# Masked attention and a graph layer on one core: the tile's turn, projection and output addition one head later, and all four mask chunks landed ahead

**Trace summary.** How to read it: one execution, slowest core, us unless ns; L and a number is a source line. 1 busy time by engine, 2 the same in 40 slices (tenths; PEclk the granted TensorE clock), 3 DMA queues, 4 the chain that set the end, 5 groups by cost and what they waited for, 6 DMA issues and landing times.

```text
span 2955.6 us, 81790 instructions
## 1 busy us (share of the span) xinstructions
PE 2862.6 (97%) x27656; PEld 2094.1 (71%) x27656; DVE 2285.8 (77%) x4839; ACT 2288.4 (77%) x3970; POOL 1491.1 (50%) x904
## 2 busy tenths in 40 slices
PE   8989999999999999999999999999999999989999
PEld 4447777777777777777777777777777777745555
DVE  2358888888888888888888888888888888845555
ACT  3248888888888888888888888888888888845654
POOL 0016666666666666666666666666666666600000
PEclk9999999999999999999999999999999999999999
DMA  5628777777777777777777777777777777655674
GB/s 194 150 50 149 142 147 148 148 150 149 150 151 152 151 152 152 152 152 152 151 150 150 150 152 152 150 153 153 153 153 153 153 153 153 124 172 204 252 265 156
DMA packets 1206276, 460.88 MB, mean 156 GB/s; under 512 B 1161936, under 2 KB 1183696, under 8 KB 1200080
## 3 DMA queue, kind: packets, MB, share of 16 engines
q1 hardware_dynamic: 1206224, 460.23, 71.0%
HBM read 166.46 MB, written 16.78 MB: 62 GB/s over the span
## 4 chain that ended last, share of the span: by engine, by line
PE 79%; DMA 6%; SPq 6%; issue 3%; DVE 3%; POOL 2%; ACT 1%; DVEq 0%; POOLq 0%; ACTq 0%
PE banks L533 24%; PE banks L564 12%; PE banks L553 12%; PE banks L573 12%; PE banks L699 7%; DMA crossT<-prob 4%; PE banks L508 4%; SPq L280 3%; PE banks L688 2%; PE banks L590 2%; PE banks L667 2%; DMA addmask<-in_adj_dram 2%; SPq L313 2%; PE banks L517 1%; DVE probT L964 1%
## 5 line engine op out<-in xcount | busy, mean ns | idle before, releaser
L952 DVE CUSTOM_DVE_ANT_0 prob<-banks,addmask 128x1024 f32<-128x1024 f32 x1024 | 1242.0, 1219 | 235.4 <-PE banks L533 139.3
L756 ACT ACTIVATE prob<-prob,neg_max 128x1024 f32<-128x1024 f32 x1024 | 1168.3, 1152 | 19.1 <-DVE neg_max L959 19.1
L454 POOL TENSOR_TENSOR prob<-prob,flank 128x1024 f16<-128x1024 f32 x512 | 1095.7, 2143 | 138.8 <-ACT flank L763 103.1
L964 DVE TENSOR_TENSOR probT<-banks,probT 128x512 f16<-128x512 f32 x1024 | 676.4, 681 | 33.3 <-ACT probT L768 33.3
L448 POOL CAST flank<-prob 128x1024 f16<-128x1024 f32 x256 | 265.6, 1037 | 852.5 <-ACT prob L756 846.4
L564 PEld LDWEIGHTS banks<-vstack,probT 128*128 128x128 f16 x8192 | 510.7, 98 | 177.7 <-DVE probT L964 53.7
L564 PE MATMUL banks<-vstack,probT 128*128 128x128 f16 x8192 | 583.4, 219 | 49.7 <-DVE probT L964 49.5
L533 PE MATMUL banks<-kstack,q_hi 128*128 128x512 f16 x2048 | 611.2, 380 | 11.6 <-DVE chunk_max L952 5.4
L533 PE MATMUL banks<-kstack,q_lo 128*128 128x512 f16 x2048 | 610.7, 380 | 0.0
L768 ACT ACTIVATE probT<-banks 128x512 f16<-128x512 f32 x1024 | 554.9, 596 | 33.4 <-PE banks L553 1.0
L573 PEld LDWEIGHTS banks<-vstack,crossT 128*128 128x128 f16 x8192 | 498.9, 98 | 72.3 <-DMA crossT<-prob 11.4
(11 more groups left out here) (81 smaller groups left out, 1643.0 us busy)
## 6 DMA issues: line engine op xcount, KB each, us to landing
flank<-in_adj_dram SPq DMA_DIRECT2D x96, 512.0 KB, 4.2
addmask<-in_adj_dram SPq DMA_DIRECT2D x16, 2048.0 KB, 7.7
flank<-in_adj_dram SPq DMA_DIRECT2D x16, 2048.0 KB, 9.5
addmask<-in_adj_dram SPq DMA_DIRECT2D x32, 512.0 KB, 4.5
q_planes<-vstack SPq DMA_DIRECT2D x8, 1024.0 KB, 5.8
q_hi<-q_planes SPq DMA_DIRECT2D x128, 64.0 KB, 2.4
q_lo<-q_planes SPq DMA_DIRECT2D x128, 64.0 KB, 2.4
kstack<-vstack SPq DMA_DIRECT2D x16, 512.0 KB, 8.2
```

The lines of the kernel that those rows point to most:

```text
L454: pool.tensor_tensor(low_plane(h, i), prob[:, h % 2, first:first + CHUNK], high_plane[:, i, :], ALU.subtract).then_inc(plane_low_ready[i], 1)
L756: act.activation(cols, cols, ACT.Exp, bias=neg_max[:, h % 2:h % 2 + 1], accum_out=chunk_sum[:, h % 2, c:c + 1]).then_inc(exp_ready, 1)
L952: dve.tensor_tensor_reduce(prob[:, h % 2, cols], score_ps[c % 2].rearrange("p b n -> p (b n)"), addmask[:, cols], 1.0, LOWEST, ALU.add, AL ...
L964: dve.tensor_tensor(probT[:, s % NPT, :, 1, :], bank_of(s).rearrange("p (b q) -> p b q", b=BS), probT[:, s % NPT, :, 0, :], ALU.subtract). ...
```

**Starting point.**

| what | value |
|---|---|
| time, median of 3 runs | 2957.73 us (2957.07 to 2964.36) |
| the profiled execution: time, span | 2957.38 us, 2955.6 us |
| TensorE matmul busy over the span | 2862.6 us (97%) |
| VectorE, ScalarE, GpSimd busy | 2285.8 us (77%), 2288.4 us (77%), 1491.1 us (50%) |
| 400 to 2400 us: TensorE, VectorE, GpSimd busy | 1952.87, 1699.18, 1246.27 us |
| granted TensorE clock, 400 to 2400 us | 1.00 |
| chain that ended last, by engine | PE 79%, DMA 6%, SPq 6%, issue 3%, DVE 3%, POOL 2% |

**Reference program.**

```python
# layer 1: attention masked by adj
adj1 = jnp.maximum(adj, eye)
q, k, v = (einsum('nd,hdk->hnk', x, W) for W in (Wqs, Wks, Wvs))
scores = einsum('hqk,hmk->hqm', q, k) * 64 ** -0.5
scores = scores + 0.01 * eye - 1e16 * (1.0 - adj1)
att = softmax(scores, axis=-1)
x = layernorm(x + einsum('hqm,hmk,hko->qo', att, v, Wo))
# layer 2: mean over neighbours
adj_norm = adj / (adj.sum(axis=1, keepdims=True) + 1e-5)
out = relu((adj_norm @ x) @ W_neigh.T + b_neigh + x @ W_self.T + b_self)
x = layernorm(x + out)
```

**Patch.** Turning `att` moves from the middle of slot (t, 0) to behind the third score chunk of that slot; its copy by ScalarE, the projection and the output addition move into slot (t, 1), and the statistics, the store and the load of the next x rows move one slot later with them. In slot 1 the addition stands between masking chunks 2 and 3. Chunk 0 of the adjacency now lands in the first third of `flank` a tile ahead; chunk 3 lands in that same third, once GpSimd has written the mask's chunk 0 from it, so within the slots 5 and 6 of the tile. GpSimd writes the mask's chunk 0 between its two subtractions in slot 5, and chunk 3 between them in slot 6. TensorE's wait for the load of Wo moves from ahead of the first slot to ahead of the second tile.

```diff
--- before.py
+++ after.py
@@ -261,10 +261,11 @@
             sp.dma_start(y_tile[:, :], x_rows[0]).then_inc(xtile_loaded, 16)
 
             def load_piece(t, c):
-                to = addmask[:, 0:CHUNK] if c == 0 else landing[:, c - 1, :]
-                sp.dma_start(to, adj_rows[t][:, c * CHUNK:(c + 1) * CHUNK]).then_inc(piece_loaded[c], 16)
+                sp.dma_start(landing[:, c % 3, :], adj_rows[t][:, c * CHUNK:(c + 1) * CHUNK]).then_inc(piece_loaded[c], 16)
 
             for c in range(NC):
+                if c == 3:
+                    sp.wait_ge(mask_ready, 1)
                 load_piece(0, c)
             for j in range(PAIRS):
                 sp.wait_ge(kv_lo, (j + 1) * NS)
@@ -300,10 +301,10 @@
 
             def next_piece(t, c):
 
-                if c == 0:
-                    wait_apart(sp, masked_ready, (t * H - 1) * NC + 1)
+                if c == 3:
+                    wait_apart(sp, mask_ready, t * NC + 1)
                 else:
-                    wait_apart(sp, mask_ready, (t - 1) * NC + c + 1)
+                    wait_apart(sp, mask_ready, (t - 1) * NC + (4 if c == 0 else c + 1))
                 load_piece(t, c)
 
             def cross_high(g, i):
@@ -334,21 +335,21 @@
                 g2, _, _ = head(t, h, 2)
                 in_tiles = later(t, 0)
                 more = in_tiles and (not isinstance(t, int) or t + 1 < T)
-                if h == 5 and more:
-                    next_piece(t + 1, 0)
                 if live(g1):
                     cross_low(g1, h1, 1)
                     cross_high(g1, 0)
                     cross_low(g1, h1, 0)
+                if h == 5 and more:
+                    next_piece(t + 1, 3)
                 if h == 7 and in_tiles and (not isinstance(t, int) or t + 2 < T):
-                    next_piece(t + 2, 1)
+                    next_piece(t + 2, 0)
                 if h == 0 and more:
+                    next_piece(t + 1, 1)
+                if h == 1 and more:
                     next_piece(t + 1, 2)
-                if h == 1 and more:
-                    next_piece(t + 1, 3)
-                if h == 2 and later(t, 1):
+                if h == 3 and later(t, 1):
                     store_tile(t - 1)
-                if h == 3 and later(t, 1):
+                if h == 4 and later(t, 1):
                     next_x(t - 1)
                 if h == 4 and more:
                     next_q(t, 0)
@@ -357,7 +358,7 @@
                 if live(g2):
                     cross_high(g2, 1)
 
-            next_piece(1, 1)
+            next_piece(1, 0)
             for h in (H - 2, H - 1):
                 slot(-1, h)
             for h in range(H):
@@ -435,11 +436,10 @@
 
             def write_mask(t, c):
                 wait_apart(pool, piece_loaded[c], 16 * t + 16)
-                if later(t, 1) and c > 0:
+                if later(t, 1):
                     wait_apart(pool, masked_ready, (t * H - 1) * NC + c + 1)
                 cols = slice(c * CHUNK, (c + 1) * CHUNK)
-                pool.tensor_scalar(addmask[:, cols], addmask[:, cols] if c == 0 else landing[:, c - 1, :],
-                                   -1.0, MASK_VAL, ALU.add, ALU.mult).then_inc(mask_ready, 1)
+                pool.tensor_scalar(addmask[:, cols], landing[:, c % 3, :], -1.0, MASK_VAL, ALU.add, ALU.mult).then_inc(mask_ready, 1)
 
             def plane_high(g, h):
                 wait_apart(pool, exp_ready, g * NC + EXP_COUNT[3])
@@ -462,13 +462,14 @@
                 more = later(t, 0) and (not isinstance(t, int) or t + 1 < T)
                 if live(g1):
                     plane_high(g1, h1)
+                    plane_low(g1, h1, 1)
+                if h == 5 and more:
+                    write_mask(t + 1, 0)
                 if h == 6 and more:
                     write_mask(t + 1, 3)
                 if live(g1):
-                    plane_low(g1, h1, 1)
                     plane_low(g1, h1, 0)
                 if h == 5 and more:
-                    write_mask(t + 1, 0)
                     write_mask(t + 1, 1)
                     write_mask(t + 1, 2)
 
@@ -546,7 +547,7 @@
                     pe.wait_ge(lo_ready, g * NPE)
                 elif s == 1 and h == 1 and later(t, 1):
                     pe.wait_ge(attT_ready, t)
-                elif s == 2 and h == 1 and later(t, 1):
+                elif s == 2 and h == 2 and later(t, 1):
                     pe.wait_ge(y_added, t)
                 for b in range(BS):
                     m = s * BS + b
@@ -584,8 +585,8 @@
 
             def project(t):
                 pe.wait_ge(attT_ready, t + 1)
-                if live((t + 1) * H):
-                    pe.wait_ge(lo_ready, (t + 1) * H * NPE + 3)
+                if live((t + 1) * H + 1):
+                    pe.wait_ge(lo_ready, ((t + 1) * H + 1) * NPE + 3)
                 for j in range(H // 2):
                     mm = pe.matmul(bank_of(2)[:, 0:D], attT[:, j * P:(j + 1) * P], wo[:, j, :],
                                    start=(j == 0), stop=(j == H // 2 - 1))
@@ -595,7 +596,7 @@
                 gb, hb, _ = head(t, h, -1)
                 g, _, _ = head(t, h, 0)
                 g2, h2, t2 = head(t, h, 2)
-                tile_done = h == 0 and later(t, 1)
+                tile_before = later(t, 1)
                 if live(gb):
                     values(gb, hb, 2)
                 if live(g):
@@ -609,32 +610,33 @@
                     values(g, h, 0)
                     turn(g, h, t, 3)
                     cross_values(g, h, 1)
-                if tile_done:
-                    turn_att(t - 1)
                 if live(g):
                     values(g, h, 1)
                 if live(g2):
                     scores(g2, h2, t2, 2)
-                if tile_done:
-                    project(t - 1)
+                if h == 0 and tile_before:
+                    turn_att(t - 1)
                 if live(g):
                     cross_values(g, h, 0)
                 if live(g2):
                     scores(g2, h2, t2, 3)
+                if h == 1 and tile_before:
+                    project(t - 1)
                 if live(g):
                     values(g, h, 3)
 
-            pe.wait_ge(wo_loaded, 32)
             for h in (H - 2, H - 1):
                 slot(-1, h)
             for h in range(H):
                 slot(0, h)
+            pe.wait_ge(wo_loaded, 32)
             with pe.Fori(1, T - 1) as t:
                 for h in range(H):
                     slot(t, h)
             for h in range(H):
                 slot(T - 1, h)
             slot(T, 0)
+            slot(T, 1)
 
             pe.wait_ge(masked_ready, T * H * NC)
             pe.wait_ge(w1_loaded, 64)
@@ -786,6 +788,8 @@
                     exps(g, h, 2)
                 if live(gb):
                     high(gb, 3)
+                if h == 1 and later(t, 1):
+                    take_turned(t - 1)
                 if live(g):
                     plane_high(g, h)
                     exps(g, h, 1)
@@ -798,8 +802,6 @@
                 if live(g1):
                     exps(g1, h1, 3)
                     exps(g1, h1, 0)
-                if h == 0 and later(t, 1):
-                    take_turned(t - 1)
 
             slot(-1, H - 1)
             for h in range(H):
@@ -1000,7 +1003,7 @@
                     max_of_row(g1, h1)
                 if live(gb):
                     keep_head(gb, hb, tb)
-                if h == 1 and later(t, 1):
+                if h == 2 and later(t, 1):
                     y_stats(t - 1)
                 if live(g):
                     low(g, 0)
@@ -1014,16 +1017,17 @@
                     masked(1)
                 if live(g):
                     invert_sum(g, h)
-                if h == 0 and later(t, 1):
-                    add_output(t - 1)
-                if h == 1 and later(t, 1):
+                if h == 2 and later(t, 1):
                     y_aggr(t - 1)
-                if h == 2 and later(t, 1):
+                if h == 3 and later(t, 1):
                     y_keep(t - 1)
                 if live(g):
                     low(g, 3)
                 if live(g2):
                     masked(2)
+                if h == 1 and later(t, 1):
+                    add_output(t - 1)
+                if live(g2):
                     masked(3)
 
             dve.wait_ge(const_ready, 2)
```

**Outcome.** Run time went down by 1.5%.

The changed kernel takes 2913.11 us (median of 4 runs, 2912.18 to 2915.26), against 2957.4 us before: a ratio of 0.9846, with a 95% interval from 0.9829 to 0.9863. That is 44 us less.

What follows compares the result with a forecast made beforehand. The prediction took TensorE to bound the attention, busy 1952.87 of 2000 us at full clock. From 2957.7 us it took 45.5 (chunk 0) and 5.1 (Wo) and added 8 (late chunk 3): 2915 us, range 2904 to 2933.

Steps and rivals of the forecast that it cites:

- The cause of the gain: VectorE's low plane at L564: TensorE's one wait a tile comes from the mask's chunk 0 landing late, 1.47 us a tile.
- The size of the gain: Attention tiles: landing chunk 0 ahead gives back 1.47 us in each of 31 tiles, 45.5 us.
- What is given back: Chunk 3 now lands late, its mask 0.9 us behind VectorE's need; charged 0.25 us a tile, 8 us.
- the slack: Between VectorE's masking of chunk 3 and the next values: about 1 us, against a mask 0.9 us late.
- The projection's later place gives nothing: VectorE's projection wait, 61.3 us or 2.3 us each, was not TensorE's; moving it a slot later was given nothing.
- The wait for Wo: Ahead of the attention's first scores: TensorE's wait of 5.1 us goes.

Runs made afterwards that it cites:

- the shift alone: Kernel before with turn, projection, output addition, statistics, store and load of x one head later; mask landing and Wo wait as before: 2986.38 us, ratio 1.0106.

**Why the total was forecast within 2 us, and which of its terms were not.**

The forecast was 2915 us (2904 to 2933), and the kernel takes 2913.1 us. Its main mechanism was right, but two terms were too small, one on each side, and two smaller steps missed.

**The cause of the gain: right.** The forecast said that TensorE's one wait a tile came from the mask's chunk 0, whose load could only be issued when the last head had been masked. With only the mask changed (where its chunks land and when GpSimd writes it), and nothing of the shift, the kernel took 2911.5 us against 2958.0 us before, a ratio of 0.985. TensorE's waits at the value matmul, 39.6 us in 27 times between 400 and 2400 us, were gone. This is the main cause of the outcome.

**The size of the gain: too small.** The forecast took the recorded wait, 1.47 us a tile, 45.5 us in all. A tile with no stall takes 72.44 us from projection to projection, and the 30 such distances of the kernel before have a mean of 74.82 us. So 2.38 us a tile, 71 us in all, were to be had. One row of waits left out the rest. Over these 30 tiles TensorE idled 53.9 us: 44.3 us in that row, 4.4 us in waits for `chunk_max` a few microseconds later, 3.3 us for crossT. With the raising of the diagonal left out of the changed kernel it idled 2.5 us over the same 30 tiles. Another 16 us lie in the busy time, 2190.7 us against 2174.7 us there. For one thing, a wait delayed TensorE by more than is recorded as idle. The same 12 matmuls and the start behind them, first in the kernel before, with a wait, then in the changed kernel without the raising:

```profile
1548.00 1.48 PE L553 MATMUL banks<-ident,prob 128*128 128x128 f32 x12
1549.80 0.61 PE L533 MATMUL banks<-kstack,q_hi 128*128 128x512 f16 x2 [0.33 <-DVE chunk_max L952]
```

```profile
1534.98 1.48 PE L554 MATMUL banks<-ident,prob 128*128 128x128 f32 x12
1536.29 0.59 PE L534 MATMUL banks<-kstack,q_hi 128*128 128x512 f16 x2
```

The next start comes after 1.80 us instead of 1.31 us, so 0.49 us late, with 0.33 us of idle time. For another, the clock fell in two tiles: from 344 to 348 and from 422 to 426 us, behind waits of 2.07 and 2.47 us, the granted clock was 0.57 and 0.60, and in the second of them 16 matmuls took 1.91 us instead of 1.06 us. The distance between two marks shows all of that, a sum of one row does not.

**What is given back: right that there is some, wrong in size and in kind.** The forecast charged 8 us for chunk 3, which now lands late. In the kernel after, the 30 tiles still take 36.5 us more than 30 times 72.44 us. Chunk 3 was indeed late, as forecast. Its load was issued 2.1 us behind the end of the subtraction in one tile (the forecast had 2.0 us, of which its working names 1.3), and in the eight tiles with the diagonal in chunk 3 its mask came 0.4 to 1.5 us behind what VectorE wanted (forecast: 0.9). But with the raising of the diagonal left out of the changed kernel (the self connection) the four groups of tiles took 72.4 to 72.5 us, the kernel 2881.7 us, and only 4.0 of the 36.5 us stayed, 3.0 of them in the first distance. VectorE still waited for chunk 3 there, up to 1.8 us a tile between 400 and 2400 us, with no recorded wait of TensorE, so the slack was larger than the 1 us of the forecast.

The step that failed is that the forecast did not look at the VectorE operation that stands between the mask and its use. It works on 128 columns, and took 0.28 us where GpSimd had nothing running. Its duration is set by what GpSimd runs when it starts: in each of the 31 other tiles, before and after, it began while an instruction of GpSimd ran and ended 0.13 to 0.15 us behind the end of that instruction. The change put GpSimd's subtraction of 2.14 us right at its start in the tiles with the diagonal in chunk 1, where it went from 0.36 to 2.10 us, and in chunk 3, from 0.55 to 2.05 us, since GpSimd goes from the late mask straight into a subtraction. In chunk 2 the change moved the subtraction away: 1.67 to 0.30 us. That is why the tiles of chunks 1 and 3 take 74.2 and 74.7 us after the change and the others 72.5 us: against the kernel before, the eight tiles of chunk 2 gained 2.5 us each, the eight of chunk 1 only 0.3 us, and the eight of chunk 3 lost 0.7 us. With the operation cut to one column it still took 1.96 us in the tiles of chunk 1, ended within 0.02 us of the end of GpSimd's instruction, and the kernel took 2913.5 us, so it is a wait and not work.

This agrees with the Trainium skill, page "SBUF — State Buffer", section "SBUF: two separate sides": there, an operation of VectorE with two inputs in SBUF and one of GpSimd that reads SBUF take a shared port pair as an exclusive lock for the whole instruction. The raising has both of its inputs in SBUF.

**The projection's later place gives nothing: right for the computing, wrong for the loads that moved with it.** The forecast said that VectorE's wait of 2.3 us a tile for the projection was no wait of TensorE. It stayed at 1.9 us a tile, and the time fell all the same. But the shift alone took 2986.4 us, 1.1% more than before. It had moved the load of the next x rows into slot 4, ahead of the four loads of q, the load of chunk 0 and the transposes on one queue. That queue was 0.66 us later from one low-plane transpose to the next, and TensorE waited 19.3 us for crossT between 400 and 2400 us instead of 1.2 us. The granted clock was low in seven stretches of some microseconds instead of two. With that one load three slots later the shift alone took 2961.0 us, a ratio of 1.0003. In the whole change chunk 0 is no longer loaded there and most of this is hidden; what is left makes chunk 3 later, and moving the load away brought the changed kernel from 2913.1 to 2909.0 us and the tiles of chunk 3 from 74.72 to 74.13 us.

**The wait for Wo: right, but 3.2 us and not 5.1 us.** The first scores moved from 194.66 to 191.49 us. Behind the wait that was taken away stood another, of 1.41 us, for VectorE's last value plane.

So the mechanism of the gain was right, but that the total came out within 2 us is luck: counted against the clean tile of 72.44 us, a gain that was 26 us too small met a loss that was 28 us too small; the first tile and the end of the attention, of which the forecast had nothing, gave 4 us more, and Wo 1.9 us less. The raising took 0.95 and 1.67 us in the tiles of chunks 0 and 2 of the kernel before as well; no run leaves it out there, so how much of the 71 us was its own and how much the late chunk 0 stays open.

**What to carry to other kernels.**

Where a pipeline repeats, take the time of its cleanest period as the floor and count the gain from whole periods, not from the largest wait's row; periods that fall into groups point at what differs between the groups. Before work is moved on GpSimd, look at which VectorE operations with two SBUF inputs will start while it runs: a tiny one lasted here until GpSimd's instruction ended, 2.1 us instead of 0.3 us, and it shows as a long duration of VectorE and in no row of VectorE's waits. A load that is moved along with a computation takes its time on the issuing queue too, 0.66 us here, and matters by what stands behind it.

**What the runs showed of the hardware that was not expected.**

- VectorE's 128x128 maximum of two SBUF tensors took 0.28 us with GpSimd idle, 2.10 us when it began 0.18 us behind the start of GpSimd's 2.14 us subtraction, and 1.96 us with one column. It also waited behind GpSimd's copies and its mask writes, which have one input: 0.36 us in the kernel before, where it began 0.21 us ahead of the end of such a copy, and 0.54 us in the kernel after. VectorE's masking, which reads one operand from PSUM, ran at 1.22 us beside the same subtractions, as it did with GpSimd idle.
- A stall of TensorE of 2.16 us in one tile of the kernel after was followed by a granted clock of 0.53 from 2029 to 2032 us, the lower level of 1.2 GHz for most of it, and the tile took 76.55 us; in the kernel before a stall of 2.44 us was followed by a clock of 1.00 from 497 us on. With the shift alone, two waits of 0.84 and 1.24 us, 2.3 us from start to start of the matmuls behind them, were followed by a clock of 0.57 from 1481 to 1485 us. So the same stall is not always priced the same; what decides it stays open.
